# Turning attention scores one 49x49 tile at a time on half of TensorE's rows

### What does this kernel compute?

```python
# x: (32, 56, 56, 96) float32; 7x7 windows, shift 3, 12 heads of 8
def _L0_conv_ref(x, qkv_w, qkv_b, proj_w, proj_b, rel_table):      # windowed attention
    ...
    attn = jnp.einsum('bhqd,bhkd->bhqk', q, k) + bias[None]        # 49 x 49 for a window and head
    attn = attn.reshape(N, num_win, HEADS, L, L) + mask[None, :, None]
    attn = jax.nn.softmax(attn, axis=-1)
    out = jnp.einsum('bhqk,bhkd->bhqd', attn, v)
    out = out @ proj_w.T + proj_b
    ...
def _L1_conv_ref(x):                                               # ratio of box sums
    s = box_sum(box_sum(x, 1, w0), 2, w1)
    num = box_sum(s * s, 3, w2)
    d = box_sum(box_sum(box_sum(x * x, 1, w0), 2, w1), 3, w2)
    ...
x = x + _L0_conv_ref(_gn(x), ...)                                  # _gn: group norm, 32 groups
x = x + _L1_conv_ref(_gn(x))
```

### Which lines change?

Each transpose takes two heads of one window: 49 rows of `T`, on the lower or the upper 64 rows of the array, and a 49 x 49 identity on the same rows as the moving operand. There are twelve in a step instead of six, the two windows in turns, and window w writes bank w of `pP`. The semaphore `turned` counts both windows' last transposes, so its waits count by two. The exponential's input and output patterns follow the new order in `pP`; `P32` is laid out as before.

```diff
                 for h in range(HP):
-                    c, at = divmod(h, HP // 2)
-                    mm = pe.transpose(pP[:, c, QN * at:QN * at + QN], T[j % 4][0:QN, 2 * h:2 * h + 2, :], pick)
-                mm.then_inc(turned, 1)
+                    for w in range(2):
+                        rows = slice(64 * w, 64 * w + L)
+                        mm = pe.transpose(pP[:, w, L * h:L * h + L], T[j % 4][rows, 2 * h:2 * h + 2, :],
+                                          ident[rows, 64 * w:64 * w + L])
+                        if h == HP - 1:
+                            mm.then_inc(turned, 1)
...
             def exponentials(j):
-                act.wait_ge(turned, j + 1)
+                act.wait_ge(turned, 2 * j + 2)
...
-                src = pP[:, :, 0:3 * QN].rearrange("p c (a q) -> p c a q", q=QN)[:, :, :, 0:2 * L]
-                act.activation(P32[j % 3][:, :, :].rearrange("p (c a w) q -> p c a (w q)", c=2, w=2), src, ACT.Exp
+                src = pP[:, :, 0:HP * L].rearrange("p w (h q) -> p w h q", q=L)
+                act.activation(P32[j % 3][:, :, :].rearrange("p (h w) q -> p w h q", w=2), src, ACT.Exp
                                ).then_inc(p_made, 1)
...
-                    dve.wait_ge(turned, j - 3)
+                    dve.wait_ge(turned, 2 * j - 6)
```

### Where does the old version spend its time?

The page is one execution under the profiler, slowest core; times in us unless marked ns, Lnnn a source line. Parts: engine busy times, 40 slices in busy tenths (PEclk is TensorE's granted clock), DMA queues, the critical chain, the costliest instruction groups (busy, mean ns, idle before and its releaser), DMA issues.

```text
span 3225.8 us, 195904 instructions
## 1 busy us (share of the span) xinstructions
PE 3123.7 (97%) x85120; PEld 2599.5 (81%) x85120; DVE 2870.6 (89%) x4882; ACT 2282.8 (71%) x4705; POOL 2267.8 (70%) x2522
## 2 busy tenths in 40 slices
PE   4999999999999999999999999999999999999997
PEld 3788888888888888888888888888888888888885
DVE  5899999999999999999999999999999999999983
ACT  2577777777777777777777777777777777777764
POOL 4577777777777777777777777777777777767763
PEclk8999999999999999999999999999999999999995
DMA  3333333333333333333333333333333333333320
GB/s 85 85 92 88 95 90 88 95 88 88 94 90 89 94 90 89 94 92 88 89 95 89 89 99 86 89 98 86 91 96 88 88 97 87 88 94 81 78 68 24
DMA packets 385888, 283.33 MB, mean 88 GB/s; under 512 B 261931, under 2 KB 384908, under 8 KB 385036
## 3 DMA queue, kind: packets, MB, share of 16 engines
q1 hardware_dynamic: 384652, 270.69, 34.2%
q10 hardware_dynamic: 384, 0.11, 0.0%
HBM read 39.35 MB, written 38.54 MB: 24 GB/s over the span
## 4 chain that ended last, share of the span: by engine, by line
PE 93%; ACT 3%; issue 2%; DVE 1%; ACTq 0%; SPq 0%; POOL 0%; DMA 0%; POOLq 0%; DVEq 0%
PE pP L472 23%; PE pO L488 16%; PE pS L460 12%; PE pM L556 6%; PE pM L573 5%; PE pM L511 5%; PE pM L442 5%; PE pM L562 5%; PE pM L394 3%; PE pM L501 3%; PE pM L400 3%; PE pM L401 3%; PE pM L402 3%; PE pM L582 2%; PE pM L529 1%
## 5 line engine op out<-in xcount | busy, mean ns | idle before, releaser
L1051 POOL TENSOR_TENSOR T<-T,MX 128x588 f32<-128x588 f32 x1024 | 1212.5, 1186 | 871.5 <-DVE MX L828 871.1
L663 ACT ACTIVATE P<-pP 128x588 f32<-128x588 f32 x1024 | 673.7, 658 | 413.0 <-PE pP L472 406.7
L821 DVE TENSOR_TENSOR T<-pS,table 128x588 f32<-128x588 f32 x1024 | 783.7, 765 | 85.4 <-PE pS L460 67.3
L472 PE MATMUL pP<-K,T 113*128 113x113 f32 x6144 | 820.0, 270 | 2.1 <-ACT P L663 1.0
L828 DVE TENSOR_REDUCE MX<-T 128x12 f32<-128x588 f32 x1024 | 778.3, 760 | 26.0
L472 PEld LDWEIGHTS pP<-K,T 113*128 113x128 f32 x6144 | 603.1, 141 | 95.4 <-issue 2.7
L488 PEld LDWEIGHTS pO<-V,P 128*17 128x17 f32 (+1 forms) x49152 | 505.6, 103 | 179.0 <-ACT P L663 69.2
L488 PE MATMUL pO<-V,P 128*32 128x18 f32 (+1 forms) x49152 | 610.5, 184 | 13.5 <-issue 12.5
L460 PE MATMUL pS<-KE,QS 128*64 128x196 bf16 (+1 forms) x8192 | 478.0, 234 | 19.9 <-DMA KE<-KS 14.3
L768 ACT ACTIVATE rd<-pM,tiny 112x384 f32<-112x384 f32 x224 | 130.2, 581 | 352.2 <-PE pM L562 352.1
L460 PEld LDWEIGHTS pS<-KE,QS 128*64 128x64 bf16 x8192 | 292.9, 109 | 53.2 <-DMA KE<-KS 14.5
(11 more groups left out here) (94 smaller groups left out, 5963.5 us busy)
## 6 DMA issues: line engine op xcount, KB each, us to landing
KE<-KS SPq DMA_DIRECT2D x512, 147.0 KB
KS<-knh SPq DMA_DIRECT2D x768, 49.0 KB
QS<-qnh SPq DMA_DIRECT2D x768, 49.0 KB
out<-tok_out SPq DMA_DIRECT2D x384, 84.0 KB
tok_in<-x SPq DMA_DIRECT2D x224, 84.0 KB
KS<-knl SPq DMA_DIRECT2D x384, 49.0 KB
QS<-qnl SPq DMA_DIRECT2D x384, 49.0 KB
tok_in<-x SPq DMA_DIRECT2D x224, 63.0 KB
```

The costliest lines, as they stand in the source:

```text
L472: mm = pe.transpose(pP[:, c, QN * at:QN * at + QN], T[j % 4][0:QN, 2 * h:2 * h + 2, :], pick)
L663: act.activation(P32[j % 3][:, :, :].rearrange("p (c a w) q -> p c a (w q)", c=2, w=2), src, ACT.Exp).then_inc(p_made, 1)
L821: dve.tensor_tensor(T[j % 4][:, :, 0:L].rearrange("p (b h) k -> p b h k", b=2), pS[:, :, 0:HALF].rearrange("p b (h k) -> p b h k", k=L), t ...
L1051: pool.tensor_tensor(t, t, MX[j % 4][:, :].unsqueeze(2).broadcast_to([128, HEADS, L]), ALU.subtract).then_inc(shifted, 1)
```

### How long did it take before?

| | before |
|---|---|
| median of 3 runs | 3227.89 us (3223.95 to 3230.11) |
| profiled execution: time, span | 3227.62 us, 3225.8 us |
| granted TensorE clock, mean | 0.986 |
| TensorE matmul busy | 3123.7 us (97%), 85120 instructions |
| TensorE weight load busy | 2599.5 us (81%), 85120 |
| VectorE busy | 2870.6 us (89%) |
| ScalarE busy | 2282.8 us (71%) |
| GpSimd busy | 2267.8 us (70%) |
| chain that ended last, TensorE's share | 93% |
| of it the turn of the scores (L472) | 23% |

### Faster or slower?

The edit hardly moved the run time (-0.43%).

| | before | after |
|---|---|---|
| median, 12 runs each | 3229.31 us (3223.95 to 3236.41) | 3217.02 us (3201.63 to 3223.78) |
| ratio after / before | | 0.9957, 95% interval 0.9942 to 0.9973 |
| span of the profiled execution | 3225.8 us | 3206.9 us |
| granted TensorE clock, mean of the profiled execution | 0.986 | 0.982 |
| TensorE matmul, weight load busy | 3123.7, 2599.5 us | 3079.5, 2490.2 us |

The account below looks back on a forecast made before the run. TensorE was taken as the bound, VectorE close behind. The turn's 0.27 us a step, 276 us in all, was cut to 155 us for VectorE's share and mutual queue waits, giving 3073 us, between 2985 and 3250 us.

Parts of the forecast that it names:

- 276 us off the turn of the scores: Transposes of the score tiles: 0.27 us less a step, 276 us in all, before allowing for waits between queues.
- VectorE's queue would hold TensorE's up: Between VectorE and TensorE: two nearly full in-order queues wait for each other, so only 155 us of 276 us is gained.
- The base of the turn: Six score transposes before the change: one turn holds 0.73 us of the chain of waits, 748 us over 1024 steps.
- the step that took 0.27 us a step: Turn of the scores: about 0.46 us a step after the change instead of 0.73 us, 0.27 us less.
- six pairs at 60 ns: Twelve new transposes: the two windows' tiles run side by side, with 0.1 us for filling about 0.46 us a step.
- The way to the other side: Turn: halves do not overlap, twelve loads queue, 0.87 us against 0.73 us; costs 143 us, ends at 3371 us; slower 0.23.

### Why was the prediction wrong in size?

It forecast 3073 us, 155 us less than before; the kernel took 3217.02 us, 12 us less. The direction was right, and TensorE is the bound before and after (busy for 495.00 and 494.28 of 500 us in the middle of the run). The forecast took 276 us off the turn of the scores (the transposes of the score tiles) and then gave up nearly half of that, because VectorE's queue would hold TensorE's up. The steps, one by one:

**The main cause, left out of the sum: one more change of tiling in each step.** Before, the whole-array transposes were followed by whole-array matmuls. Now twelve 64-row tiles stand between matmuls on 64 columns and matmuls on the whole array. At such a change the next group's weights are no longer loaded ahead: by medians over the trace, their load starts 2 ns before the first matmul, where it was 95 ns before the change, as if the array had to run empty first. The sum had no term for that. One 49-row transpose put ahead of the six in the old kernel cost 112.6 us more than a 65-row whole-array one at the same place (3400.33 against 3287.69 us), 0.11 us for each of 1024 steps; with two changes more instead of one, the excess was 251 us (3538.76 us, a single run). The change pays that price once a step: by this estimate (12.3 + 112.6, worked out, not run) the 12 us would have been about 125 us without it. In the changed kernel one part of it shows in the groups behind the turn. Here are the lines of three of the five groups that can follow it, a projection, a box sum and the first of the query, key and value matmuls, before, and then after (busy us, mean ns; line numbers shift by the diff's three lines):

```profile
L511 PE MATMUL pM<-OT,PT 97*96 97x392 f32 x512 | 211.2, 493 | 1.9 <-DVE numt L914 1.9
L562 PE MATMUL pM<-csq,K 112*112 112x384 f32 x448 | 188.8, 503 | 7.0 <-ACT csq L760 7.0
L400 PE MATMUL pM<-XH,WH 97*96 97x392 bf16 x512 | 169.9, 332 | 1.9 <-DVE WL L894 1.2 <-DVE qnl L834 0.8
```

```profile
L514 PE MATMUL pM<-OT,PT 97*96 97x392 f32 x512 | 230.6, 532 | 2.6 <-DVE numt L917 1.7 <-issue 0.5
L565 PE MATMUL pM<-csq,K 112*112 112x384 f32 x448 | 208.7, 549 | 7.0 <-ACT csq L763 7.0
L400 PE MATMUL pM<-XH,WH 97*96 97x392 bf16 x512 | 179.7, 351 | 1.9 <-DVE WL L897 1.2 <-DVE knl L843 0.2 <-issue 0.2
```

They are the same instructions, longer by 19, 20 and 10 us in all. From start to start, over all steps between 300 and 2900 us of the two traces, the five groups that follow a turn take 58 ns a step more. The other part lies at the turn's end: from the start of its last transpose to the next group pass 153 ns, where it was 97 ns before (medians). Together that is 0.11 us a step, the price that the added transposes showed.

The Trainium skill says it outright (TensorEngine Tiling (Array Packing), Tiling Modes, Key Properties): changing the tiling mode, not just the tile, drains TensorE. These runs agree and give the price, 0.11 us. The prediction could have taken the sign, though not the price, from its own trace, where load and matmul start together at each change of tiling.

**The base of the turn was read too large.** The prediction took 0.73 us a turn from the chain of waits. The chain counts from the end of one group to the end of the next. In the trace before, the group ahead of a turn ends 0.07 us after the turn has started, and the turn's last transpose ends 0.16 us after the next group has started, so the piece holds 0.09 us of a tail that overlaps the next group. From start to start a turn took 0.64 us, and that is the time that can be saved. So the step that took 0.27 us a step failed: over all steps between 300 and 2900 us of the two traces, worked out from the starts of all matmuls, the turn went from 638 to 518 ns, 120 ns or 123 us in all. The whole step went only from 3.037 to 3.001 us: the groups behind the turn took 58 ns back, and the matmuls that multiply by the values and those that make the values 19 and 8 ns.

**The turn itself was estimated nearly right, and for the right reason.** The prediction let the two windows' transposes run as six pairs at 60 ns, with 0.1 us for filling: 0.46 us. In the trace a pair's two tiles start 3 to 7 ns apart, the first pair 0.10 us ahead of the second, the others 62 ns (median) from one to the next. What was missing is the end, the 153 ns from the last tile to the next group, which the change of tiling lengthens and which makes it 0.52 us.

**VectorE took nothing back.** The prediction cut its sum by nearly half because two nearly full queues would make each other wait. That brought the forecast nearer to the result by luck, for the traces do not show this wait growing. TensorE's waits for VectorE sum to 14.6 us before and 14.1 us after, over all lines of the waits of TensorE. What grew was its idle time without a releaser ("issue"), from 18.7 to 46.8 us. The two largest such lines, before:

```profile
PE pO L488 <- issue: 12.5, 24, 1.0
...
PE pS L460 <- issue: 4.1, 9, 1.0
```

and after:

```profile
PE pO L491 <- issue: 25.1, 49, 1.3
...
PE pS L460 <- issue: 6.7, 12, 1.1
```

The kernel issues 12288 instructions more on TensorE, but their number alone does not explain it: with the six tiles of one half issued ahead of the other half's, at the same number and a slower pace (3334.1 us), that time was 22.5 us. The profile names no releaser, but the records of the trace point to one. Of these gaps of over 0.1 us behind the first 300 us (36 before, 92 after), every two neighbours lie a whole multiple of 256 TensorE instructions apart, within a few of them. All 36, and 88 of the 92, end 1.2 to 1.65 us after a 16 KB packet landed on the DMA queue that the page calls instruction; of arbitrary moments a tenth would. That queue had 677 packets before and 725 after, one more for each 256 of the 12288 instructions. So TensorE seems to wait there for its own instructions; no run varied that.

**The ends of the run gave back some more.** Counted from turn to turn, the 864 steps behind the first 96 are 36 ns shorter each, 31 us in all, but the spans differ by 19 us. The first 96 steps took 278 us instead of 273, and what comes behind the 960th took 269 us instead of 263. In the kernel after, TensorE was granted the lower of its two clocks, 1.2 GHz, for 23.9, 13.7 and 79.9 us; in the kernel before there were two such stretches, of 20.5 and 72.6 us. The last of each is the end of the run. The 13.7 us are new; there the kernel after shows (busy us of each engine, then the granted clock):

```profile
150.00:160.00 10.00, 8.90 (x306) 6.65 (x299) 7.86 (x14) 4.90 (x11) 5.80 (x7) 1.00 0.26 63
160.00:170.00 10.00, 9.04 (x304) 6.93 (x304) 8.63 (x16) 4.98 (x10) 5.71 (x10) 1.00 0.48 114
170.00:180.00 10.00, 8.79 (x240) 6.86 (x242) 6.22 (x11) 5.19 (x12) 5.48 (x6) 0.73 0.24 60
180.00:190.00 10.00, 10.00 (x269) 8.04 (x262) 7.43 (x13) 5.66 (x16) 4.08 (x5) 0.59 0.53 122
```

and the kernel before:

```profile
160.00:170.00 10.00, 10.00 (x316) 7.98 (x315) 9.67 (x18) 5.45 (x11) 6.77 (x10) 1.00 0.51 120
170.00:180.00 10.00, 9.88 (x317) 8.22 (x315) 9.08 (x16) 7.64 (x22) 6.22 (x7) 1.00 0.26 64
```

Before the fall from 2.4 to 1.2 GHz, at 174.5 us, the engine had been busy for 8.90 and 9.04 of 10 us, where the kernel before has 10.00 in the second of these stretches. Not every such stretch ends in a fall: between 130 and 140 us the kernel after was busy for 8.44 of 10 us, and the clock stayed. The mean granted clock is 0.979 to 0.984 in all twelve runs of the changed kernel and 0.986 in the runs of the kernel before that were taken beside the experiments. How much of the 12 us between 31 and the span's gain is the clock's and how much the idle time's was not separated.

**The way to the other side** supposed that the halves do not overlap and that the kernel then ends at 3371 us. With the six tiles of one half issued ahead of the other's, the second half started 0.17 us behind the first and overlapped it only in part, and the kernel took 3334.1 us, longer than before the change. So the mechanism would have turned the sign; with the tiles in turns, as the change has them, the halves overlap almost wholly.

### What carries over to other kernels?

Before tiling one stage of a TensorE-bound kernel, count the changes of tiling in a step: here one more costs 0.11 us a step, by the estimate above nine tenths of what the smaller tiles would have won. In a timeline a change is seen where a group's weight load starts together with its first matmul; a load that starts ahead, as by 95 ns behind the old turn, is one without. Issue the tiles of different parts of the array in turns: in blocks, the second part starts late. Read what a stage can save from start to start, and look at the next group's time before booking a shorter piece of the chain as gain.

### What did the runs show of the hardware?

- One more change of tiling a step, by a single transpose of 49 columns on 64 rows, costs 0.11 us (112.6 us for 1024 of them).
- From the second on, transposes of 49 columns start every 62 ns on a 64-row half (median), and both halves keep this pace at once, into two banks. Whole-array transposes of 113 columns start every 97 ns. Of tiles issued six on one half and six on the other, the second half's began 0.17 us behind the first's.
- A whole-array transpose of 65 moving columns ahead of six others added 56 ns a step (57.5 us / 1024).
- TensorE's idle time without a releaser rose from 18.7 to 46.8 us as the pace of its instructions rose. Its gaps of over 0.1 us lie whole multiples of 256 TensorE instructions apart, and 88 of 92 end 1.2 to 1.65 us after a packet of the instruction queue landed; that the engine waits for its instructions fits this, and was not varied in a run.
